# One low-half transpose of the attention weights moved from DMA to TensorE and ScalarE

## The edit

The low half of tile 53 (`LOW_BY_PE`) gets no DMA transpose. TensorE transposes it in twelve blocks into two banks of PSUM, in the first part, before the products of block 5; ScalarE copies it into the ring ahead of the last tile's high half; the second and third part wait for this copy. The counts of the low transposes are lowered by one for odd tiles from 53 on, and VectorE waits for TensorE's transposes before it writes tile 55 into the same buffer.

```diff
+LOW_BY_PE = TILES - 3
+def low_transposes(m, parity):
+    return transposes(m, parity) - (m >= LOW_BY_PE and parity == LOW_BY_PE % 2)
...
             def transpose_low(m):
+                if m == LOW_BY_PE:
+                    return
                 sp.wait_ge(p_low, m + 1)
...
+            def transpose_last_low():
+                pe.wait_ge(p_pad, 2)
+                pe.wait_ge(masked, TILES - 1)
+                pe.wait_ge(p_low, LOW_BY_PE + 1)
+                o = ps[:, 0:2].bitcast(F16).rearrange("p a b -> p (a b)")
+                for t in range(KT):
+                    last = nc.tensor.transpose(o[:, P * t:P * (t + 1)], PL[:, LOW_BY_PE % 2, P * t:P * (t + 1)], ident16[:])
+                last.then_inc(low_trans, 1)
...
             def weigh_part(k):
...
                 for p in range(2):
-                    pe.wait_ge(lT_dma[p], 16 * transposes(m, p))
+                    pe.wait_ge(lT_dma[p], 16 * low_transposes(m, p))
+                if k > 0:
+                    pe.wait_ge(low_copied, 1)
                 for t in range(KT):
+                    if k == 0 and t == 5:
+                        transpose_last_low()
...
             high_oT(JOINT - 1)
+            (first, end, at), = ring_parts(LOW_BY_PE)
+            act.wait_ge(low_trans, 1)
+            nc.scalar.copy(PT[:, 1, :, at:at + end - first],
+                           ps[:, 0:2].bitcast(F16).rearrange("p a (t q) -> p (a t) q", q=P)[:, 0:KT, :]).then_inc(low_copied, 1)
             high_half(TILES - 1)
...
                 if m >= 2:
-                    dve.wait_ge(lT_dma[m % 2], 16 * transposes(m - 2, m % 2))
+                    dve.wait_ge(lT_dma[m % 2], 16 * low_transposes(m - 2, m % 2))
+                if m == LOW_BY_PE + 2:
+                    dve.wait_ge(low_trans, 1)
```

More of the change, by code:

```diff
@@ L336, in decoder_kernel @@
         cT_dma = [sem(f"cT_dma{k}") for k in range(2)]
+        low_trans, low_copied = sem("low_trans"), sem("low_copied")
         cT_trans, cT_copied = sem("cT_trans"), sem("cT_copied")
```

## What the kernel has to compute

```python
q = (text_hidden @ Wq).reshape(B, T_text, N_HEADS, HEAD_DIM).transpose(0, 2, 1, 3)
...
scores = jnp.einsum('bhtd,bhsd->bhts', q, k) / scale
scores = jnp.where(mask, scores, -jnp.inf)
attn = jax.nn.softmax(scores, axis=-1)
...
out = jnp.einsum('bhts,bhsd->bhtd', attn, v)
...
x = _layernorm(x + _L0_xattn_ref(x, ctx_1024, mask_BxS2_bf1, ...), axis=-1)
x = _layernorm(x + _L0_ffn_ref(x, ...), axis=-1)
```

## Baseline

| | us |
|---|---|
| three runs, median (lowest to highest) | 443.34 (441.7 to 443.5) |
| profiled execution, its own time | 442.93 |
| profiled execution, span | 441.2 |
| busy: PE, DVE, ACT | 410.9, 331.5, 273.0 |
| low half of tile 53 (DVE L1551) in the trace | 306.23 to 308.01 |
| output copy of job 13 (ACT L1273) | 309.06 to 309.58 |
| third part (PE L921), first product | 321.94 |

### One profiled run, no edit

The page is one execution under the profiler, slowest core; times in us unless marked ns, Lnnn a source line. Parts: engine busy times, 40 slices in busy tenths (PEclk is TensorE's granted clock), DMA queues, the critical chain, the costliest instruction groups (busy, mean ns, idle before and its releaser), DMA issues.

```text
span 441.2 us, 7481 instructions
## 1 busy us (share of the span) xinstructions
PE 410.9 (93%) x2764; PEld 241.4 (55%) x2764; DVE 331.5 (75%) x640; ACT 273.0 (62%) x357; POOL 66.0 (15%) x92
## 2 busy tenths in 40 slices
PE   7999999798999799999999999999898999999991
PEld 4688644244456354445555456555685566666651
DVE  4598769999979778979979888879768654554334
ACT  4546649879877659869769888858525222233333
POOL 3151810004113004113114001000301000000000
PEclk9999999999999999999999999999999999999998
DMA  8965726999999999999999999989998999999541
GB/s 257 378 165 110 153 77 130 185 188 203 201 203 182 186 180 207 220 196 213 204 213 176 166 204 188 199 130 205 205 270 200 232 258 241 272 257 246 79 50 42
DMA packets 241036, 84.59 MB, mean 192 GB/s; under 512 B 200744, under 2 KB 240488, under 8 KB 240744
## 3 DMA queue, kind: packets, MB, share of 16 engines
q1 hardware_dynamic: 240762, 83.89, 95.0%
q10 hardware_dynamic: 238, 0.23, 0.1%
HBM read 33.83 MB, written 0.46 MB: 78 GB/s over the span
## 4 chain that ended last, share of the span: by engine, by line
PE 56%; DVE 18%; DMA 10%; SPq 8%; ACT 4%; issue 3%; DVEq 0%; ACTq 0%
PE ps L873 10%; DMA ra<-ra 9%; DVE ra L1551 6%; PE ps L1116 6%; PE ps L1075 5%; DVE ra L1526 5%; SPq L435 5%; PE ps L1044 4%; PE ps L885 4%; PE ps L837 3%; PE ps L839 3%; PE ps L838 3%; PE ps L1102 3%; SPq L429 3%; PE ps L805 2%
## 5 line engine op out<-in xcount | busy, mean ns | idle before, releaser
L1551 DVE SCALAR_TENSOR_TENSOR ra<-ra,rr 128x1500 f16<-128x1500 f32 x56 | 99.6, 1778 | 14.2 <-DMA ra<-ra 14.2
L873 PE MATMUL ps<-ra,c 128*128 128x448 f16 x504 | 103.2, 352 | 1.4 <-DMA ra<-ra 0.9
L1526 DVE CUSTOM_DVE_ANT_0 ra<-ps,rb 128x1500 f32<-128x1500 f32 x56 | 96.3, 1719 | 7.9 <-PE ps L839 6.2
L1262 ACT ACTIVATE ra<-ra,rr 128x1500 f16<-128x1500 f32 x56 | 86.1, 1538 | 24.1 <-issue 24.1
L1253 ACT ACTIVATE ra<-ra,nm 128x1500 f32<-128x1500 f32 x56 | 86.5, 1545 | 18.1 <-DVE nm L1526 18.0
L873 PEld LDWEIGHTS ps<-ra,c 128*128 128x128 f16 x504 | 48.3, 98 | 46.4 <-issue 2.8
L837 PE MATMUL ps<-rb,rc 128*128 128x500 f16 x168 | 63.0, 375 | 6.5 <-ACT rb L1233 3.7
L839 PE MATMUL ps<-rb,rc 128*128 128x500 f16 x168 | 62.7, 373 | 0.0
L838 PE MATMUL ps<-rb,rc 128*128 128x500 f16 x168 | 62.7, 373 | 0.0
L546 POOL CAST c<-rb 128x512 f16<-128x512 f32 x24 | 14.7, 611 | 143.2 <-DVE ra L1551 118.3
L837 PEld LDWEIGHTS ps<-rb,rc 128*128 128x128 f16 x168 | 16.3, 97 | 25.6 <-ACT rb L1233 5.4
(11 more groups left out here) (211 smaller groups left out, 548.4 us busy)
## 6 DMA issues: line engine op xcount, KB each, us to landing
ra<-in_L_ffn_w_gate SPq DMA_DIRECT2D x6, 768.0 KB, 5.9
ra<-in_L_ffn_w_up SPq DMA_DIRECT2D x6, 768.0 KB, 8.3
ra<-in_L_ffn_w_down SPq DMA_DIRECT2D x6, 768.0 KB, 10.6
rb<-in_ctx SPq DMA_DIRECT2D x16, 256.0 KB
ra<-in_L_xattn_Wq SPq DMA_DIRECT2D x1, 2048.0 KB, 10.1
ra<-in_L_xattn_Wo SPq DMA_DIRECT2D x1, 2048.0 KB, 17.9
ra<-ra SPq DMA_TRANSPOSE x124, 4.3
rb<-in_ctx SPq DMA_DIRECT2D x8, 192.0 KB
```

The source lines that it names most:

```text
L873: last = nc.tensor.matmul(o, c16[:, (g // 2) % 4, ch, t, :], PT[:, ph, t, cols], start=(t == 0 and ch == 0 and ph == 0), stop=(t == KT - 1 ...
L1262: nc.scalar.activation(PH[:, m % 2, 0:SK], sc[:, m % 3, :], ACT.Copy, scale=rr[:, m % 3:m % 3 + 1]).then_inc(p_high, 1)
L1526: nc.vector.tensor_tensor_reduce(out=sc[:, n % 3, :].rearrange("p (k s) -> p k s", s=KB), in0=ps[:, NB * (n % 2):NB * (n % 2 + 1), 0:KB], ...
L1551: nc.vector.scalar_tensor_tensor(PL[:, m % 2, 0:SK], sc[:, m % 3, :], rr[:, m % 3:m % 3 + 1], PH[:, m % 2, 0:SK], ALU.mult, ALU.subtract). ...
```

## On the chip

The kernel needs nearly the same time, 0.31% less.

The changed kernel takes 442.0 us (median of 20 runs, 440.08 to 444.23) against 443.35 us before (20 runs, 441.7 to 446.62). The ratio is 0.9969, with a 95% interval of 0.9955 to 0.9982: a gain of 1.4 us, between 0.8 and 2.0 us. The prediction was 442.6 us, with a gain of 0.14%; the time lies in its range and on the side that it forecast, and the gain is larger than its sum.

What follows compares the result with a forecast made beforehand. TensorE sets the pace except for a 1.42 us DMA wait; with transposes at 0.8 us, part 2 starts at 313.1, not 313.74, taking 0.6 us off 443.34. Predicted 442.6 us, range 440.9 to 444.2.

Steps and rivals of the forecast that it cites:

- What set the end before: Ahead of part 2: TensorE sets the pace except for a 1.42 us wait for tile 53's low-half DMA transpose.
- the relief of the queue: Rival from the experiments, given no chance: one DMA less lets later transposes and weight loads go out earlier.
- The two prices: Before part 2: twelve transposes push products back 0.7 to 0.9 us; TensorE reaches part 2 at 312.33 + 0.8 = 313.1.
- The input in time: In part 1: tile 53's low half is ready at 308.01, transposes come at about 308.4, so TensorE should not wait.
- The copy off the path: ScalarE's copy takes about 1.5 us, from near 309.6 to near 311.1, done before TensorE can ask for it.
- how the high half moves: The last high half, begun at 310.95 before, slips by only 0.2 us behind the copy.
- The rest keeps it: After part 2 starts: part 3 at 321.94 is not held up; the rest follows TensorE and keeps the 0.6 us.
- two times off: VectorE starts the last low half about 1 us earlier; the last low transpose is issued some 0.4 us before 316.20.

## Afterwards

### Why the prediction was right, and where its sum was too small

**What set the end before: right.** The prediction said that TensorE sets the pace but for one wait, for the DMA transpose of tile 53's low half ahead of part 2. That is the main cause of the measured gain. The trace before has 1.42 us of idle TensorE there and the changed kernel none, and the time from part 1's first product to part 2's fell from 7.57 to 6.66 us. With the DMA put back and waited for, beside the new transposes, the kernel took 443.04 us against 443.36 us for the kernel before in the same series (ratio 1.0001, 0.9984 to 1.0018): the gain was gone, as far as the runs can tell, and TensorE waited again, for 0.37 us. With a DMA of the same size at the same place that nobody waits for, the time from part 1 to part 2 stayed 6.67 us. So the gain is the wait, not the relief of the queue.

**The two prices: right in kind, both too high, and this made the sum too small.** Both are sizes of terms, and the mechanism stands. The prediction priced the twelve transposes at 0.7 to 0.9 us, taken as 0.8; they took 0.67 us in TensorE's stream. This term was mis-sized because it came from the busy time of eight transposes (0.61 us), which includes the end of the pipeline; the starts that follow each other are closer, 0.67 / 12 = 0.056 us each. And it let part 2 begin at the end of the four products of zeros, 1.03 us after their start; in the changed kernel it began 0.86 us after it, before the modelled end of the last one. The two make 0.13 + 0.17 = 0.30 us, which is what lies between the 0.6 us forecast and the 0.91 us of the two traces. With neither transposes nor copy nor DMA the stretch was 6.00 us, which confirms the price on TensorE and leaves nothing for the copy.

The Trainium skill, in "VectorE: DVE Perf Modes", under "The three transpose paths", gives 390 ns for a 128x128 bf16 transpose on TensorE and 1309 ns by DMA; the same page, under "Rules for kernel authors", advises TensorE where PSUM will do as the destination. The traces here agree that TensorE's way is the shorter one, though not with the sizes for several blocks in a row: twelve f16 blocks in a row took 0.67 us of TensorE's stream plus a copy of 1.42 us on ScalarE, and by DMA they landed 5.1 to 5.2 us after the issue.

**The input in time: right.** The prediction said that the low half would be ready before TensorE came to it. It was, by 0.29 us (309.27 against 309.56 for the first transpose; the load of its weights began at 309.42, 0.15 us after the low half). With the transposes ahead of the first product TensorE waited 1.82 us for VectorE, and the stretch was 8.65 us.

**The copy off the path: right, but not how the high half moves.** The prediction had the copy take about 1.5 us and push the last high half back by 0.2 us. The copy took 1.42 us and never held TensorE, and the high half began 0.15 us earlier relative to part 1 (4.63 us against 4.78). What the prediction left out is what ScalarE had been waiting for there. By the code the last high half needs the DMA transpose of tile 53's high half landed, as it writes the same buffer. In the three traces without the copy it began 4.21 to 4.35 us after that transpose was issued: the kernel before idled 1.38 us and began at 4.78, the kernel with neither transposes, copy nor DMA idled 1.20 us and began at 4.61, and the kernel before without its products of zeros, where the queue was on time, idled 0.82 us and began at 4.23. In the changed kernel's trace the queue was on time too, and the high half began, at 4.63, as the copy ended. So the copy fills a gap when the queue is behind, and when it isn't the copy holds the high half up, by some 0.4 us (an estimate, 4.63 less 4.23); TensorE had no wait from it in either case.

**The rest keeps it: right, with two times off.** The forecast was that part 3 is not held up and all later work follows TensorE. Part 2 to part 3 took 8.19 or 8.20 us in all eight traces, and the rest 119.2 to 119.3 us. VectorE began the last low half 6.21 us after part 1's start instead of 7.53: 1.3 us earlier, where about 1 was forecast. The last low transpose went out 9.12 us after part 1's start instead of 10.03: 0.91 us earlier, not 0.4.

**The size of the gain in the runs: partly open.** The median moved by 1.4 us (0.8 to 2.0), the traces by 0.91. Three traces of kernels that wait for the DMA (before, DMA put back beside the transposes, before without products of zeros) have 7.57, 7.20 and 7.16 us from part 1 to part 2, by how far the queue was behind when the low half was ready (0.4, 0.03 and 0.03 us). Against 6.66 us this makes the gain 0.5 to 0.9 us, the upper end within the interval of the runs and the lower one not. Being behind is not rare: with the same code up to there, tile 53's high transpose went out later than part 1's first product in five of the eight traces (by 0.23 to 0.45 us) and earlier in three (by 0.12 to 0.18). But no trace shows more than the 0.91 us. The kernel with the DMA that nobody waits for, whose stretches are the changed kernel's, gained less in its runs (ratio 0.9984, 0.9967 to 1.0002). So part of the 1.4 us is likely chance, but this isn't shown: part 1 starts anywhere from 305.38 to 307.43 in the eight traces, with the same code up to there, and this spread of 2 us lies over every comparison of times.

### What to carry to other kernels

When one transfer in a serial queue is the last thing a busy engine waits for, work of that engine up to the length of the wait is a good trade for it; here 0.67 us of transposes bought back a wait of 1.42 us (1.58 us by the distance between starts, as 0.67 + 0.91), and put after 15 products they had their input in time, where put first they cost 1.82 us of idling. Price added work by the distance between starts in the stream, not by the busy time of a group, whose pipelined end is hidden by what follows. For a change under half a per cent, measure from a fixed point just ahead of it to the next ones in the trace: here the spread upstream was twice the effect.

### What the runs showed of the hardware

A DMA transpose of 128x1536 f16 within the chip's memory landed 5.2 us after its issue in the trace before, 5.1 with the DMA put back beside the transposes, 5.1 for the one that nobody waits for and 5.2 in the kernel before without the products of zeros, though the queue took only 1.64 to 1.87 us to issue it. Eight products of zeros started 0.87 us more ahead of part 2 than four, and the granted clock was 1.00 in this stretch with eight, with four and, in the kernel before, with none, where TensorE idled for 1.86 us. But without products of zeros five of ten executions had a mean granted clock of 0.985 to 0.990 over the whole kernel, and of the other kernels' 132 executions whose clock is on record only two were at 0.990 or lower. Where in the kernel the clock fell in those five no trace shows, and their times don't stand out of the spread: the ratio to the kernel before was 1.0006 (0.9981 to 1.0032).
